# Expert mixing and the linear layer as one pipeline of five groups behind the expert loop, the bias as a third product on TensorE

## The chip, the cores and the metric

The kernel runs on one core of one Trainium2 chip. The metric is the device time of one execution in microseconds (us). Engines are named as in the profile: PE is TensorE, DVE is VectorE, ACT is ScalarE, POOL is GpSimd, SP is SyncE, which issues most DMAs.

## What is computed

A graph of 3125 nodes with 256 features goes through two layers. Each layer adds a graph part and an expert part to `x`. The places that matter here, from the reference:

```python
x = x + _L0_gnn_ref(_layernorm(x), edge_index, ...)
# layer 0, expert part: attention over 32768 edges gives scores, two of four experts per node
w = jax.nn.softmax(topk_s, axis=-1)
for ei in range(NUM_EXPERTS):
    g = jnp.where(topk_i == ei, w, 0.0).sum(-1)
    hh = jax.nn.gelu(x @ W1[ei] + b1[ei], approximate=False)
    out = out + g[..., None] * (hh @ W2[ei] + b2[ei])
# layer 1, graph part: a linear layer on the normalised rows, scaled by norm, then 50000 edges
x = h @ W.T + b
x = norm * x
msg = x[src]
agg = jax.ops.segment_sum(msg, dst, num_segments=h.shape[0])
return agg * norm
```

Here `h` is the row-wise layernorm of the updated `x`. The last part (layer 1, experts) is not touched.

## The kernel before

All 3125 rows lie in SBUF as `X`, 25 tiles of 128 rows (`NT`), which are handled as 5 groups (`NG`) of 5 tiles (`GT`). The stages run one behind the other, each as a block in which every engine has its own list of instructions and semaphores join them: a sort, a message pass over the 50000 edges (`mp0`), the GIN layer, the attention stage, the mixing, the linear stage, a second message pass (`mp1`), an add, and the last experts.

**The expert loop** (second block of `stage_gat`) does two jobs in lockstep. It has 20 steps (`STEPS`), one for each group `g` and expert `e`. PE forms the hidden layer of the group's 5 tiles (L1487, four blocks `m`), ACT applies Gelu to each block (L1330), PE forms the output tile by tile (L1501), and DVE copies each out of PSUM with the bias added into `yo` (L1428), which SP stores to HBM (`y_d`, L1290). Beside it each step handles 14 slots (`STEP`) of 128 sorted edges: POOL gathers the source rows, one indirect DMA a slot, into the half of `gat_gs` that step n+2 will read (L1305); ACT hands it the indices (`put`, L1312, behind Gelu of block 1); DVE builds one-hots (L1351, L1358); PE looks up destination values (L1457, between the hidden blocks) and sums the messages (L1470, between the output tiles); DVE computes scores (`scores`, L1367 to L1373), which wait for the gathers and stand ahead of the step's first copy, and adds the sums (`add_up`, L1385, 14 additions on addresses read from registers). 20 x 14 slots hold the 280 that can be needed.

**The mixing** (third block of `stage_gat`) starts when the loop has ended. DVE computes the gates in a chain of 32 small operations (L1540 to L1579). Each group's four expert outputs are loaded back from HBM (L1627) and multiplied into `X`: groups 0 to 2 by DVE (L1588, 20 operations a group), groups 3 and 4 by ACT (product, L1621) and POOL (sum, L1606). DVE takes the row statistics (L185).

**The linear stage** (`stage_lin`) follows behind a barrier: the moments of all 25 tiles at once (L197 to L205), then per tile normalise on DVE (L214), two transposes on PE (L227), a copy on ACT (L1695), two products on PE (L1722), a bias row times `norm` on ACT (L1686), and product times `norm` plus that row on DVE (L1676). SP stores each group to `rows_table` (L1655), from which `mp1` gathers. POOL clears the accumulator `acc` (L1660).

Of the kernel before, what the change touches and what calls it, by code (L numbers as in the profile page):

```python
# [18 lines left out]
P = 128  # L19
# [42 lines left out]
STEPS = NG * NE  # L62
GSLOTS = ET2 + NT - 1
STEP = -(-GSLOTS // STEPS)
GSLOTS = STEPS * STEP
# [29 lines left out]
def build(nc, a, out):  # L95
# [22 lines left out]
    with ctx:  # L118
# [18 lines left out]
        valid = sb("valid", [P, 2])  # L137
        X = sb("X", [P, NT, D])
# [16 lines left out]
        gat_bkt = sb("gat_bkt", [1, STEPS * WORDS], i32)  # L155

        def stage_consts():
            s_iota, s_c = sem("iota_made"), sem("const_step")
            with nc.sbuf_tensor("iota_i", [P, P], i32) as iota_i, nc.sbuf_tensor("pidx_i", [P, 1], i32) as pidx_i, \
# [8 lines left out]
                def _(dve):  # L168
# [3 lines left out]
                    nc.vector.memset(eps_col[:, :], EPS)  # L172
                    nc.vector.memset(valid[:, :], 1.0)
# [357 lines left out]
        class EdgeSort:  # L531
# [4 lines left out]
            def __init__(self, t, table, place):  # L536
# [14 lines left out]
                self.at_f = t("es_at_f", [1, STEPS, 4 * WORDS])  # L551
# [482 lines left out]
        def stage_gat(acc):  # L1034
# [5 lines left out]
            with tmp:  # L1040
# [17 lines left out]
                td_turned = u("gat_td_turned", [NT, DW, P])  # L1058
                td_slot = u("gat_td_slot", [P, PARTS, DW, GSLOTS], bf16)
                td_rest = u("gat_td_rest", [P, DW, GSLOTS])  # L1060
# [13 lines left out]
                with nc.psum_tensor("gat_pre", [P, 8, 512], f32) as pre, nc.Block() as block:  # L1074
# [84 lines left out]
                    def _(act):  # L1159
# [30 lines left out]
                        nc.scalar.copy(td_turned[:, :, :].rearrange("p (b w) r -> p b (w r)", b=2), pre[0:NT, 3:5, :]).then_inc(s_tc, 1)  # L1190
# [49 lines left out]
                gs = u("gat_gs", [P, 2 * STEP, TW])  # L1240
# [3 lines left out]
                msg = u("gat_msg", [P, STEP, TW])  # L1244
                parts = u("gat_parts", [P, 2, STEP, PARTS, TW], bf16)
                drow = u("gat_drow", [P, 2, STEP * P], bf16)
                hot = u("gat_hot", [P, 2 * STEP, P], bf16)
                hot_t = u("gat_hot_t", [P, 2 * STEP, P], bf16)
                dst_now = u("gat_dst_now", [P, STEP, DW])
                td_now = u("gat_td_now", [P, 2, PARTS, DW, STEP], bf16)  # L1250
# [3 lines left out]
                for k in range(2 * STEP):  # L1254
                    done[k] += 16 * (STEPS // 2)
# [5 lines left out]
                s_a, s_g, s_y = sem("ex_hidden"), sem("ex_gelu"), sem("ex_out")  # L1261
                s_ye, s_u, s_free = sem("ex_out_copied"), sem("ex_stored"), sem("ex_out_free")
                share = lambda n, k: range(n * k // 4, n * (k + 1) // 4)

                with nc.psum_tensor("gat_acc", [P, 512], f32) as ps, nc.psum_tensor("gat_gd", [P, 512], f32) as pd, \
# [8 lines left out]
                    def _(sp):  # L1274
# [9 lines left out]
                        def group(g, final):  # L1284
                            for e in range(NE):
                                if not (final and e >= NE - 2):
                                    sp.wait_ge(s_hot, g * NE + (e + 1))
                                    rows(e, g * NE + (e + 2))
# [3 lines left out]
                                sp.sem_inc(s_free, 1)  # L1292

                        with sp.Fori(0, NG - 1) as g:
                            group(g, False)
                        group(NG - 1, True)

                    @block.gpsimd
                    def _(pool):
                        with pool.Fori(0, NG) as g:  # L1300
                            for e in range(NE):
                                pool.wait_ge(s_ix, g * NE + (e + 1))
                                pool.sem_inc(s_begun, 1)
                                for k in tiles(e):
                                    pool.indirect_dma_start(  # L1305
                                        out=gs[:, k, :], out_offset=None, in_=srct_d,
                                        in_offset=bass.IndirectOffsetOnAxis(ap=ix[:, k:k + 1], axis=0)).then_inc(src_sem[k], 16)

                    @block.scalar
                    def _(act):  # L1310
# [13 lines left out]
                        def group(g, final):  # L1324
                            for e in range(NE):
                                n = g * NE + e
                                act.wait_ge(s_y, g * (NE * GT) + (e * GT + 1))
                                for m in range(KF):
# [3 lines left out]
                                    if m == 1 and not (final and e >= NE - 2):  # L1332
                                        act.wait_ge(s_msg, n + 1)
                                        put(e, (n + 2) * STEP)
                                if not (final and e == NE - 1):
                                    weights(e + 1, n + 1)

# [3 lines left out]

                    @block.vector
                    def _(dve):
                        V = nc.vector
                        dve.sem_inc(s_ye, 1)
# [60 lines left out]

                        for e in range(2):
# [4 lines left out]
                        for q in range(PARTS):  # L1412
                            split(0, q)

                        def group(g, final, first=False):
                            for e in range(NE):
                                n = g * NE + e
                                more, ahead = not (final and e == NE - 1), not (final and e >= NE - 2)
                                if first and e == 0:
                                    dve.sem_inc(s_add, 1)  # L1420
                                else:
                                    add_up(n - 1, n + 1)
                                if more:
                                    scores(e + 1, n + 1, g * 32 + 16 * ((e + 1) // 2 + 1))
                                dve.wait_ge(s_free, n + 1)
                                for k in range(GT):
                                    dve.wait_ge(s_y, g * (NE * GT) + (e * GT + k + 2))
                                    V.tensor_tensor(yo[:, e % 2, k * D:(k + 1) * D], p2[:, (e * GT + k) % 2, 0:D], b2[:, e, :],  # L1428
                                                    ALU.add).then_inc(s_ye, 1)
                                    if k == 0 and more:  # L1430
                                        one_hots(e + 1, n + 1)
                                    if k == 1 and ahead:
                                        dve.wait_ge(s_gd, n + 1)
                                        lookups(e, n + 2, g * 32 + 16 * (e // 2 + 2))
                                    if k == 2 and more:
                                        messages(e + 1, n + 1)
                                        split(e + 1, 0)
                                    if k == 3 and more:
                                        for q in range(1, PARTS):
                                            split(e + 1, q)  # L1440

                        dve.wait_ge(s_exw, WLOADS)
                        group(0, False, True)
                        with dve.Fori(1, NG - 1) as g:
                            group(g, False)
                        group(NG - 1, True)
                        add_up(STEPS - 1, STEPS + 1)

                    @block.tensor
                    def _(pe):  # L1450
# [28 lines left out]
                        def group(g, final):  # L1479
                            for e in range(NE):  # L1480
                                last_step = final and e == NE - 1
                                for m in range(KF):
# [8 lines left out]
                                    if not last_step:  # L1491
# [4 lines left out]
                                pe.wait_ge(s_g, g * (NE * KF) + ((e + 1) * KF + 1))  # L1496
                                for k in range(GT):
                                    v = e * GT + k
                                    pe.wait_ge(s_ye, g * (NE * GT) + max(v, 1))
                                    for c in range(KF):  # L1500
                                        last = nc.tensor.matmul(p2[:, v % 2, 0:D], hh[:, c, k * P:(k + 1) * P], w2[:, c, e, :],  # L1501
                                                                start=(c == 0), stop=(c == KF - 1))
                                    last.then_inc(s_y, 1)
                                    if k < 4:
# [4 lines left out]
                        group(NG - 1, True)  # L1509
                loop.close()  # L1510


                agg = t("gat_agg", [P, NT, HK])
# [543 lines left out]
```

## Time and profile before

| | us |
|---|---|
| runs (three) | 2179.38, 2183.58, 2182.82 |
| their median | 2182.82 |
| the profiled execution | 2183.98 |
| its span | 2182.0 |
| PE busy in the span | 1657.3 (76%) |
| DVE busy | 1166.8 (53%) |
| ACT busy | 785.3 (36%) |
| POOL busy | 1139.8 (52%) |

The span is the time from the first to the last instruction of the profiled execution, and every stretch below is in us from its start. Busy times are sums over all stages, so they do not say what bounds one of them.

### The profile page before, as it was taken

How to read it: one execution, taken by the hardware profiler on the slowest of the kernel's cores; microseconds unless marked ns; L12 is line 12 of the kernel's file. 1: busy time of each engine (PE TensorE's matmuls, PEld its weight loads, DVE VectorE, ACT ScalarE, POOL GpSimd, SP SyncE). 2: the span in 40 equal slices, each digit the busy share in tenths (PEclk: the TensorE clock that was granted, in tenths of full speed). 3: DMA queues.
4: the chain of work that ended last, by engine and by line, in shares of the span. 5: the costliest groups of instructions: out<-in, count | busy, mean ns of one | idle time of the engine just before them, and what ended most of it. 6: DMA issues, size and time to landing. Idle time of an engine off the chain costs nothing. (4 is left out here: it accounts for less than half of the span.)

```text
span 2182.0 us, 29284 instructions
## 1 busy us (share of the span) xinstructions
PE 1657.3 (76%) x6376; PEld 1037.2 (48%) x6376; DVE 1166.8 (53%) x3370; ACT 785.3 (36%) x2185; POOL 1139.8 (52%) x1141
## 2 busy tenths in 40 slices
PE   0367777777779874999999920788988999845998
PEld 0145544444444562777777720433333343324776
DVE  6666655555544432554555569555555555574434
ACT  0069998888716252223223222400000000012221
POOL 1477777777720005776676404277777777730000
PEclk9789999999999856999999965856556555657999
DMA  4233333333320111222222351233333333321000
GB/s 138 58 104 106 104 105 104 105 105 104 106 41 2 61 33 31 66 53 69 60 57 69 51 223 37 89 106 105 104 106 105 105 106 104 105 41 44 24 12 23
DMA packets 89571, 172.90 MB, mean 79 GB/s; under 512 B 29879, under 2 KB 53032, under 8 KB 89512
## 3 DMA queue, kind: packets, MB, share of 16 engines
q0 software_dynamic: 49280, 113.04, 19.8%
q1 hardware_dynamic: 40232, 59.23, 8.0%
q8 instruction: 18, 0.29, 0.1%
q14 instruction: 41, 0.34, 0.1%
HBM read 148.59 MB, written 23.60 MB: 79 GB/s over the span
## 5 line engine op out<-in xcount | busy, mean ns | idle before, releaser
L774 POOL DMA_INDIRECT mp_rows<-rows_table,mp_idx x840 | 811.1, 966 | 325.6 <-issue 278.3
L823 PE MATMUL mp_ps<-mp_rows,mp_hot 128*128 128x257 f32 x1680 | 734.1, 541 | 227.8 <-DMA mp_rows<-rows_table,mp_idx 170.8
L823 PEld LDWEIGHTS mp_ps<-mp_rows,mp_hot 128*128 128x128 f32 x1680 | 338.5, 242 | 613.0 <-DMA mp_rows<-rows_table,mp_idx 392.2
L807 DVE TENSOR_TENSOR acc<-acc,mp_ps 128x257 f32 x840 | 355.6, 423 | 345.6 <-PE mp_ps L823 190.3
L1305 POOL DMA_INDIRECT gat_gs<-gat_src_table,gat_ix x280 | 287.4, 1026 | 138.3 <-issue 81.8
L793 DVE TENSOR_SCALAR mp_hot<-iota,mp_drel 128x128 f32<-128x128 f32 x864 | 209.4, 305 | 126.8 <-issue 122.0
L749 ACT COPY mp_drel<-slot_dst 128x3 f32 (+1 forms) x280 | 52.1, 186 | 539.8 <-PE mp_ps L823 452.5
L1501 PE MATMUL ex_ps<-ex_w,ex_hh 128*128 128x256 f32 x800 | 199.2, 392 | 19.2 <-ACT ex_hh L1330 15.5
L1487 PE MATMUL ex_ps<-acc,H 128*128 (+1 forms) x640 | 192.3, 447 | 0.1
L1501 PEld LDWEIGHTS ex_ps<-ex_w,ex_hh 128*128 128x128 f32 x800 | 144.9, 191 | 38.7 <-issue 15.0
L681 PE MATMUL es_table<-es_cum,es_onehot 128*128 128x280 f32 x520 | 144.8, 401 | 0.0
L666 ACT ACTIVATE es_dist<-iota_q,es_q_neg 128x280 f32<-128x280 f32 x260 | 135.0, 519 | 26.0 <-PE es_table L681 26.0
L1487 PEld LDWEIGHTS ex_ps<-acc,H 128*128 128x128 f32 x640 | 120.2, 195 | 41.3 <-issue 2.4
L672 ACT ACTIVATE es_onehot<-es_span,es_key,es_key_neg 128x128 f32<-128x128 f32 x260 | 126.2, 485 | 20.6 <-issue 20.6
L1385 DVE TENSOR_TENSOR gat_sums<-gat_sums,gat_acc 128x20 f32 x280 | 49.1, 175 | 124.8 <-issue 124.8
L674 ACT ACTIVATE es_cum<-es_dist 128x280 f32<-128x280 f32 x260 | 109.2, 420 | 0.0
L681 PEld LDWEIGHTS es_table<-es_cum,es_onehot 128*128 128x128 f32 x520 | 99.2, 191 | 19.3
L668 ACT ACTIVATE es_span<-iota,es_r_neg 128x128 f32<-128x128 f32 x260 | 100.3, 386 | 0.0
L1330 ACT ACTIVATE ex_hh<-ex_ps,ex_b 128x640 f32<-128x640 f32 x80 | 63.5, 794 | 100.1 <-PE ex_ps L1487 100.1
L1156 POOL PARTITION_ALL_REDUCE gat_gall<-gat_gmax x1 | 0.4, 391 | 188.3 <-DVE gat_gmax L1129 188.3
L1913 PE MATMUL moe_ps<-moe_ht,moe_w 128*128 x320 | 88.6, 438 | 9.9 <-ACTq L1932 9.9
L1926 PE MATMUL moe_ps<-moe_w,moe_hh 128*128 128x256 f32 x400 | 87.6, 380 | 4.8 <-ACT moe_hh L1939 4.8
(376 smaller groups left out, 1625.6 us busy)
## 6 DMA issues: line engine op xcount, KB each, us to landing
mp_rows<-rows_table,mp_idx POOLq DMA_INDIRECT x840, 2.7
expert_outputs<-ex_yo SPq DMA_DIRECT2D x20, 640.0 KB, 3.1
gat_yst<-expert_outputs SPq DMA_DIRECT2D x4, 2560.0 KB, 22.8
gat_drow<-gat_dst_rows SPq DMA_DIRECT2D x20, 448.0 KB, 3.6
gat_gs<-gat_src_table,gat_ix POOLq DMA_INDIRECT x280, 2.4
rows_table<-H SPq DMA_DIRECT2D x5, 640.0 KB, 3.9
rows_table<-lin_out SPq DMA_DIRECT2D x5, 640.0 KB, 3.3
X<-in_x SPq DMA_DIRECT2D x1, 3072.0 KB
```

The lines of the kernel that those rows point to most:

```text
L666: nc.scalar.activation(self.dist[:, w + j, :], iota_q[:, :], ACT.Abs, bias=self.q_neg[:, bass.ds(n * SETS + j, 1)])
L668: nc.scalar.activation(self.span[:, w + j, :], iota[:, :], ACT.Abs, bias=self.r_neg[:, bass.ds(n * SETS + j, 1)])
L672: nc.scalar.activation(self.row_hot[:, z + j, :], self.span[:, w + j, :], ACT.Relu, bias=self.key[:, bass.ds(n * SETS + j, 1)], scale=self ...
L674: last = nc.scalar.activation(self.slot_hot[:, z + j, :], self.dist[:, w + j, :], ACT.Relu, bias=1.0, scale=-1.0)
L681: last = nc.tensor.matmul(self.table[:, 0:GSLOTS], self.row_hot[:, z + j, :], self.slot_hot[:, z + j, :], start=False, stop=False, skip_gr ...
L774: pool.indirect_dma_start(out=rows[:, k, 0:D], out_offset=None, in_=rows_d, in_offset=bass.IndirectOffsetOnAxis(ap=idx[:, k:k + 1], axis=0 ...
L793: last = nc.vector.tensor_scalar(hot[:, k, :], iota[:, :], drel[:, k:k + 1], None, ALU.is_equal)
L807: last = nc.vector.tensor_tensor(to, to, ps[:, (u % 2) * UNIT + k, 0:RW], ALU.add)
L823: last = nc.tensor.matmul(ps[:, (u % 2) * UNIT + k, 0:RW], hot[:, u * UNIT + k, :], rows[:, u * UNIT + k, :], start=True, stop=True)
L1305: pool.indirect_dma_start(out=gs[:, k, :], out_offset=None, in_=srct_d, in_offset=bass.IndirectOffsetOnAxis(ap=ix[:, k:k + 1], axis=0)).th ...
L1487: last = nc.tensor.matmul(p1[:, m % 2, n, 0:HN], w1[:, c, e, m * P:(m + 1) * P], HT[:, c, bass.ds(g * GN + n * HN, HN)], start=(c == 0), s ...
L1501: last = nc.tensor.matmul(p2[:, v % 2, 0:D], hh[:, c, k * P:(k + 1) * P], w2[:, c, e, :], start=(c == 0), stop=(c == KF - 1))
```

## The change

- **Fewer edge steps.** The edges take 18 steps (`ESTEPS`) in place of 20, with 16 slots each in place of 14 (288 in all). The last two expert steps have no edge work. The temporary tiles of the edge work are carved out of one room, `gat_edge_room`.
- **PE's wait.** The output of a step's first tile waits for each Gelu block by itself, no longer for all four ahead of it.
- **Gates in the loop.** DVE computes the gates between the copies of expert 2 of the last group (L1554 to L1579) and ahead of those of expert 3 (L1582 to L1602), and mixes group 0 there as well (L1614). The last group's outputs stay in SBUF (`y_first`, `yo`) and are not stored.
- **Loads back.** SP loads group 0 when the edge work no longer needs the room, then groups 2 and 3, and group 1 into group 0's place once that is mixed.
- **One pipeline.** The groups come in the order 0, 2, 4, 3, 1 (`MIXED`). For each, DVE does 20 mixing operations, the row statistics, the moments (7 small operations on 5 columns), and behind ACT's square root the reciprocal and the shift. ACT normalises the 5 tiles (L1441), copies the transposed tiles (L1420), multiplies the products by `norm` into `lin_out` (L1429), and clears a fifth of `acc` (L1450). PE transposes (L231) and forms three products a tile: `ones` times the bias row (L1782), and the two of before (L1784). ACT and POOL no longer mix, POOL no longer clears `acc`, and `stage_lin` is gone.

```diff
+ESTEPS = STEPS - 2
+ELAST = ESTEPS - (NG - 1) * NE
-STEP = -(-GSLOTS // STEPS)
+STEP = -(-GSLOTS // ESTEPS)
...
+                        sp.wait_ge(s_hot, ESTEPS)
+                        sp.wait_ge(s_gd, ESTEPS)
+                        sp.wait_ge(s_mv, ESTEPS * PARTS)
+                        reload(0)
+                        sp.wait_ge(s_mm, ESTEPS + 1)
+                        reload(2)
+                        sp.wait_ge(s_a, STEPS * KF)
+                        reload(3)
+                        sp.wait_ge(s_mixed, GT)
+                        reload(1)
...
+                                if final and e == ELAST:
+                                    act.wait_ge(s_sq, 1)
+                                    nc.scalar.activation(s1[:, :, :], s1[:, :, :], ACT.Sqrt).then_inc(s_q, 1)
...
+                        for q, g in enumerate(MIXED):
+                            sl = slice(g * GT, (g + 1) * GT)
+                            act.wait_ge(s_lmv, q + 1)
+                            nc.scalar.activation(rstd[:, sl], mv[:, sl, 1], ACT.Sqrt).then_inc(s_lsd, 1)
+                            act.wait_ge(s_lnr, q + 1)
+                            for k in range(GT):
+                                s, i = q * GT + k, g * GT + k
+                                if q:
+                                    act.wait_ge(s_lt, s - GT + 1)
+                                nc.scalar.activation(lin_h[:, k, :], X[:, i, :], ACT.Identity, bias=nmr[:, i:i + 1],
+                                                     scale=rstd[:, i:i + 1]).then_inc(s_lh, 1)
+                                if k:
+                                    staged(s - 1)
+                                if k >= 2:
+                                    finish(q, k - 2)
+                            staged((q + 1) * GT - 1)
+                            for k in range(GT - 2, GT):
+                                finish(q, k)
+                            nc.scalar.activation(acc[:, q * per:(q + 1) * per], zero_col[:, 0:1].to_broadcast([P, per]), ACT.Copy)
...
+                        for q in range(1, NG):
+                            for e in range(NE):
+                                mix(MIXED[q], e)
+                            row_sums(q)
+                            moments(q)
+                            shifts(q)
...
-                                pe.wait_ge(s_g, g * (NE * KF) + ((e + 1) * KF + 1))
                                 for k in range(GT):
                                     v = e * GT + k
                                     pe.wait_ge(s_ye, g * (NE * GT) + max(v, 1))
                                     for c in range(KF):
+                                        if k == 0:
+                                            pe.wait_ge(s_g, g * (NE * KF) + (e * KF + c + 2))
...
+                        for s in range(NT):
+                            if s % GT == 0:
+                                turn(s)
+                            if s % GT < GT - 1:
+                                turn(s + 1)
+                            pe.wait_ge(s_lc, s + 1)
+                            if s >= 4:
+                                pe.wait_ge(s_lo, s - 3)
+                            nc.tensor.matmul(py[s % 4], ones[0:1, :], lin_b[0:1, :], start=True, stop=False)
+                            for c in range(KD):
+                                last = nc.tensor.matmul(py[s % 4], lin_t[:, s % GT, c * P:(c + 1) * P], lin_wt[:, c, :],
+                                                        start=False, stop=(c == KD - 1))
+                            last.then_inc(s_ly, 1)
```

On DVE, before, behind the last `add_up` of the loop (the names: `gat_agg` and `gat_den` are sums of the attention, `gat_gate` the gates, `gat_yst` and `H` the loaded outputs):

```order
L1577 TENSOR_REDUCE gat_s<-gat_gate 128x25
L1578 RECIPROCAL gat_s<-gat_s 128x25
L1579 TENSOR_TENSOR gat_gate<-gat_gate,gat_s 128x100
L1588 SCALAR_TENSOR_TENSOR X<-H,gat_gate,X 128x256 x20
L185 BN_STATS stats<-X 128x6 x5
L1588 SCALAR_TENSOR_TENSOR X<-gat_yst,gat_gate,X 128x256 x20
L185 BN_STATS stats<-X 128x6 x5
L1588 SCALAR_TENSOR_TENSOR X<-gat_yst,gat_gate,X 128x256 x20
L185 BN_STATS stats<-X 128x6 x15
```

On DVE, now, in the last expert step (L1520 is the copy out of PSUM, five a step):

```order
L1601 RECIPROCAL gat_s<-gat_s 128x25
L1602 TENSOR_TENSOR gat_gate<-gat_gate,gat_s 128x100
L1614 SCALAR_TENSOR_TENSOR X<-gat_edge_room,gat_gate,X 128x256 x15
L1520 TENSOR_TENSOR ex_yo<-ex_ps,ex_b 128x256
L1614 SCALAR_TENSOR_TENSOR X<-gat_edge_room,gat_gate,X 128x256 x5
L1520 TENSOR_TENSOR ex_yo<-ex_ps,ex_b 128x256
L1642 BN_STATS stats<-X 128x6 x5
L1520 TENSOR_TENSOR ex_yo<-ex_ps,ex_b 128x256
L1625 TENSOR_TENSOR stats<-stats 128x5
```

The gates and the first group's mixing stand between copies on which PE's next output tile waits.

On ACT, now, the first twelve rows of one group of the pipeline (`gat_hot_room` holds the normalised tiles, `ex_hh` the transposed ones, `ex_w` the finished rows; PE's products lie in `ex_ps`, `gat_acc` and `gat_gd`):

```order
L1435 ACTIVATE rstd<-mv 128x5
L1441 ACTIVATE gat_hot_room<-X,gat_nmr,rstd 128x256 x2
L1420 COPY ex_hh<-ex_ps 128x256
L1441 ACTIVATE gat_hot_room<-X,gat_nmr,rstd 128x256
L1420 COPY ex_hh<-ex_ps 128x256
L1429 ACTIVATE ex_w<-ex_ps,norm 128x256
L1441 ACTIVATE gat_hot_room<-X,gat_nmr,rstd 128x256
L1420 COPY ex_hh<-ex_ps 128x256
L1429 ACTIVATE ex_w<-ex_ps,norm 128x256
L1441 ACTIVATE gat_hot_room<-X,gat_nmr,rstd 128x256
L1420 COPY ex_hh<-ex_ps 128x256
L1429 ACTIVATE ex_w<-gat_acc,norm 128x256
```

Three kinds of tile work are on ACT's one queue, and the next group's square root stands behind all of them and behind the clearing.

## Rows read from the trace of the kernel before

**Rows 1.** Busy time by stage: core, stretch, length, PE, PEld, DVE, ACT, POOL; clock, DMA.

```profile
112.00:612.00 500.00, 369.12 (x1365) 240.44 (x1364) 278.09 (x850) 416.61 (x1304) 378.47 (x400) 0.99 0.36 105
...
832.00:1271.00 439.00, 401.50 (x2560) 309.16 (x2560) 212.61 (x645) 120.20 (x157) 287.38 (x280) 0.97 0.24 57
...
1352.00:1400.00 48.00, 31.65 (x152) 24.58 (x152) 28.07 (x63) 24.45 (x57) 5.45 (x1) 0.88 0.23 76
```

**Rows 2.** The group of the loop's gathers: busy, mean ns, idle before it and releasers.

```profile
L1305 POOL DMA_INDIRECT gat_gs<-gat_src_table,gat_ix x280 | 287.4, 1026 | 138.3 <-issue 81.8 <-ACT gat_ix L1312 56.5
```

**Rows 3.** Timeline of one steady step: start us, us, engine, line, what, [idle <-releaser].

```profile
961.93 2.32 PE L1487 MATMUL ex_ps<-acc,H 128*128 x8
...
968.32 0.94 POOL L1305 DMA_INDIRECT gat_gs<-gat_src_table,gat_ix  x1 [2.32 <-ACT gat_ix L1312]
...
971.41 0.79 ACT L1330 ACTIVATE ex_hh<-ex_ps,ex_b 128x640 f32<-128x640 f32 x1 [1.56 <-PE ex_ps L1487]
...
972.33 1.99 PE L1501 MATMUL ex_ps<-ex_w,ex_hh 128*128 128x256 f32 x8 [0.78 <-ACT ex_hh L1330]
...
982.47 2.32 PE L1487 MATMUL ex_ps<-acc,H 128*128 x8
```

**Rows 4.** Timeline of the loop's start.

```profile
832.33 1.19 POOL L1305 DMA_INDIRECT gat_gs<-gat_src_table,gat_ix  x1 [23.60 <-ACT gat_ix L1312]
...
850.46 0.94 POOL L1305 DMA_INDIRECT gat_gs<-gat_src_table,gat_ix  x1 [0.30 <-issue]
...
852.84 0.51 DVE L1367 TENSOR_REDUCE gat_dst_now<-gat_gd 128x112 f32<-128x336 f32 x1 [13.48 <-DMA gat_gs<-gat_src_table,gat_ix]
...
872.34 3.46 PE L1501 MATMUL ex_ps<-ex_w,ex_hh 128*128 128x256 f32 x8 [3.58 <-DVE ex_yo L1428]
```

**Rows 5.** Timeline from the loop's last copy to the finished gates.

```profile
1271.35 0.42 DVE L1428 TENSOR_TENSOR ex_yo<-ex_ps,ex_b 128x256 f32<-128x256 f32 x1 [1.69 <-PE ex_ps L1501]
...
1280.33 0.58 DVE L1540 TENSOR_TENSOR gat_agg<-gat_ts,gat_self 128x400 f32<-128x400 f32 x1 [0.31 <-PEq L1267]
...
1295.47 0.26 DVE L1579 TENSOR_TENSOR gat_gate<-gat_gate,gat_s 128x100 f32<-128x100 f32 x1
```

**Rows 6.** Timeline of the mixing on VectorE, groups 0 and 1.

```profile
1295.97 8.49 DVE L1588 SCALAR_TENSOR_TENSOR X<-H,gat_gate,X 128x256 f32<-128x256 f32 x20 [0.24 <-DVE gat_gate L1579]
...
1306.34 29.21 DVE L1588 SCALAR_TENSOR_TENSOR X<-gat_yst,gat_gate,X 128x256 f32<-128x256 f32 x20
```

**Rows 7.** Timeline of the linear stage and the first work behind it.

```profile
1357.98 2.09 ACT L1686 ACTIVATE lin_bn<-lin_b,norm 128x256 f32<-128x256 f32 x5
...
1360.38 2.07 PE L1722 MATMUL lin_py<-lin_wt,lin_stt 128*128 128x256 f32 x4 [0.23 <-ACT lin_stt L1695]
...
1371.22 1.03 PE L1722 MATMUL lin_py<-lin_wt,lin_stt 128*128 128x256 f32 x4
...
1371.34 0.48 DVE L1676 SCALAR_TENSOR_TENSOR lin_out<-lin_py,norm,lin_bn 128x256 f32 x1 [0.28 <-PE lin_py L1722]
...
1400.24 0.19 ACT L749 COPY mp_drel<-slot_dst 128x3 f32<-128x3 f32 x1 [3.31 <-PEq L1647]
```

**Rows 8.** Timeline of one group of five tiles in the attention stage.

```profile
778.25 0.20 ACT L1179 ACTIVATE rstd<-mv 128x5 f32<-128x5 f32 x1
...
778.90 1.09 ACT L1184 ACTIVATE ex_hh<-X,gat_nmr,rstd 128x256 f32<-128x256 f32 x2 [0.45 <-DVE gat_nmr L1118]
...
780.90 0.37 ACT L1171 COPY acc<-gat_pre 128x256 f32<-128x256 f32 x1 [0.90 <-PE gat_pre L227]
...
780.98 1.73 DVE L1106 BATCH_NORM_STATS2 stats<-X 128x6 f32<-128x256 f32 x5
...
783.50 0.17 DVE L1115 SCALAR_TENSOR_TENSOR mv<-stats 128x5 f32<-128x5 f32 x1
```

**Rows 9.** Busy time and granted clock: that group, then the linear stage.

```profile
780.00:785.00 5.00, 4.96 (x25) 4.56 (x24) 3.38 (x14) 2.87 (x7) 0.00 (x0) 0.50 0.00 0
...
1365.00:1396.00 31.00, 25.95 (x133) 20.15 (x131) 18.35 (x46) 18.55 (x44) 0.00 (x0) 1.00 0.24 85
```

More of the change, by code:

```diff
@@ new lines, in stage_gat @@
+                room, at = {}, GT * D
+                for v, w in small:
+                    room[v] = hot_room[:, at:at + NT * w].rearrange("p (t w) -> p t w", w=w)
+                    at += NT * w
+                agg, den, sc, rank = (room[v] for v, _ in small)
+                s1 = u("gat_s1", [P, NT, 1])
+                over = u("gat_over", [P, 2, NT, NE, NE])
+                before = u("gat_before", [P, NE, NE])
+                gate = u("gat_gate", [P, NT, NE])
+                by_tile = lambda ap: ap.rearrange("p (t d) -> p t d", d=D)
@@ L1405, in split, with copy_out, edge_step @@
                                 dve.drain()
+                        def copy_out(g, e, k, to):
+                            dve.wait_ge(s_y, g * (NE * GT) + (e * GT + k + 2))
+                            V.tensor_tensor(to[:, k * D:(k + 1) * D], p2[:, (e * GT + k) % 2, 0:D], b2[:, e, :],
+                                            ALU.add).then_inc(s_ye, 1)
+                        def edge_step(g, e, more, ahead, first=False):
+                            n = g * NE + e
+                            if first:
+                                dve.sem_inc(s_add, 1)
+                            else:
+                                add_up(n - 1, n + 1)
+                            if more:
+                                scores(e + 1, n + 1, g * 32 + 16 * ((e + 1) // 2 + 1))
+                            last_group = not ahead
+                            if not last_group:
+                                dve.wait_ge(s_free, n + 1)
+                            for k in range(GT):
+                                copy_out(g, e, k, y_first[:, e, :] if last_group else yo[:, e % 2, :])
+                                if k == 0 and more:
+                                    one_hots(e + 1, n + 1)
+                                if k == 1 and ahead:
+                                    dve.wait_ge(s_gd, n + 1)
+                                    lookups(e, n + 2, g * 32 + 16 * (e // 2 + 2))
+                                if k == 2 and more:
+                                    messages(e + 1, n + 1)
+                                    split(e + 1, 0)
+                                if k == 3 and more:
+                                    for q in range(1, PARTS):
+                                        split(e + 1, q)
@@ L1413, in _ @@
                             split(0, q)
-                        def group(g, final, first=False):
+                        dve.wait_ge(s_exw, WLOADS)
+                        for e in range(NE):
+                            edge_step(0, e, True, True, first=(e == 0))
+                        with dve.Fori(1, NG - 1) as g:
                             for e in range(NE):
[L1417 to L1447, printed above, removed]
+                                edge_step(g, e, True, True)
+                        g = NG - 1
+                        for e in range(ELAST):
+                            edge_step(g, e, e < ELAST - 1, False)
@@ L1480, in group @@
                             for e in range(NE):
-                                last_step = final and e == NE - 1
+                                more = not (final and e >= ELAST - 1)
                                 for m in range(KF):
@@ L1490, in group @@
                                     last.then_inc(s_a, 1)
-                                    if not last_step:
+                                    if more:
                                         if m == 0:
```

420 lines of the change are left out of this document (206 added, 214 removed).

## The prediction

> **What bounds the kernel now.** I read the busy times by stage first, since the totals mix stages with different limits. In the first message pass [rows 1] POOL issues 400 gathers in 500 us, one each 1.25 us, and nothing there is removed. In the expert loop [rows 1] PE is busy 401.5 of 439 us, so the loop is PE's. Behind it the engines take turns. The loop's last copy is at 1271.35, the gates begin at 1280.33 and end at 1295.7 [rows 5]. DVE mixes from 1295.97 on [rows 6], the linear stage runs from 1352 [rows 1], and the second message pass begins at 1400.24 [rows 7]. So 128 us lie between the last copy of the loop and the second pass, in which PE works for 32. That stretch is what the change rebuilds, and the loop is what pays for it.
>
> Next I read one step of the loop. It runs from 961.93 to 982.47, 20.5 us: 9.5 us of hidden blocks, then 0.96 us in which the output waits for the fourth Gelu (971.41 plus 0.79, then 972.33), then 10.1 us of output tiles, 2.03 each [rows 3]. POOL has room in it: it waits 2.32 us for indices [rows 3]. Over the loop 280 gathers are busy 287.4 us with 81.8 us of issue between them, 369.2 / 280 = 1.319 us each, and another 56.5 us is waiting for indices [rows 2].
>
> **The edges in 18 steps of 16.** PE's step loses the 0.96 us and gains two slots of small products, some 0.2 us, and so would take 19.8 us. POOL's becomes 16 x 1.319 = 21.1 us. I conclude that **the edge steps pass from PE to POOL**: indices for the set after next are handed over some 6 us into a step, and POOL is then still busy with the set before, so its waits go and its gathers set the pace. 288 x 1.319 = 380 us from the first gather at 832.33 [rows 4], plus 0.5 us that I allow for tables of 288 columns in place of 280 in the stages ahead. In the first message pass the wider tables are hidden behind POOL: ACT is busy 416.6 of 500 us there and can grow by 3% at most [rows 1]. The last gather starts at 1211. From such a start to the scores it is 2.4 us (850.46 to 852.84) [rows 4], the scores and the copy behind them take 2.2, and three output tiles 6.1, so edge step 17 (the last) begins on PE at 1222. The bounds: 0.94 + 0.31 = 1.25 us a gather, if none were slowed (20 us less, and PE at 19.8 us a step is then the bound at nearly the same point), and 1.52 us, if the waits for indices stayed ((369.2 + 56.5) / 280, 58 us more). I take 1.319, which holds the slow gathers and none of the waits.
>
> **The last two expert steps.** Step 17 takes PE 19.6 us, to 1241.6. In the two behind it PE needs 38 us, but DVE has more to do: a last copy (0.8), 16 additions into the sums (1271.8 to 1280.0 for 14 on DVE, so 9.4), the gates (15.4), ten copies of 0.42, group 0's 20 mixing operations (8.5), its statistics and moments (780.98 to 783.67, so 2.7), square root and shift (0.65) [rows 5, 6, 8]. Together 41.6 us, so PE waits some 3 us for copies and group 0's shift is ready at 1283.2. Before, the gates alone ended at 1295.7. The loads back are in time: the first is issued as the last messages are split, near 1220, and needed near 1262; the others have 30 us and more. ACT's table loads lie in its waits. If group 0's load were late, everything behind would move by as much.
>
> **The pipeline.** For one group DVE needs 8.5 + 2.7 + 0.65 = 11.9 us, its mixing at 0.425 us an operation as in group 0 [rows 6]. The 29.21 us of group 1 are no measure: POOL was adding beside it, and no longer does. The chain over ACT and PE is longer. The first product starts some 1.6 us after the shift (two normalisations in 1.09, a transpose, a copy of 0.37) [rows 8]. Four product records, one tile, take 1.03 us at the high clock and 2.07 at the low [rows 7]; the third product makes six records of them, 1.55 and 3.1 us a tile. A contraction of one row could be cheaper than one of 128; between nothing and the full price I take the full, as its columns are the same 256. The clock is the open point. PE idles 3 us and more between groups. In the loop's start an idle of 3.58 us was followed by eight products in 3.46 us, where eight take 1.99 otherwise [rows 4, 3], and the linear stage began at the low of the two levels (1.2 GHz) and held the high one (2.4 GHz) from 1365 on [rows 7, 9]. So I cost one and a half tiles of each group cold: 1.6 + 1.5 x 3.1 + 3.5 x 1.55 + 0.5 for the last multiply = 12.2 us. Then ACT clears 1285 columns, which at the 0.79 us for 640 [rows 3] is 1.6 us, and only then takes the next square root, 0.65 us to the shift. **A group takes 14.4 us**, four of them 57.6, and the last ends 12.2 after its shift: 1283.2 + 57.6 + 12.2 = 1353.0. From the last row finished to 1400.24 it was some 4 us (ACT's queue stood idle for the last 3.31 of them), which stays [rows 7], and the barrier that stood ahead of the linear stage, some 0.8 us, now stands here. The second pass begins at 1357.8 in place of 1400.24, **42.4 us earlier**. Behind it nothing changes.
>
> ACT multiplies rows in place of DVE. It took 2.09 us for five such multiplications, 0.42 each, where DVE's operation takes 0.48 [rows 7], so I cost the move at 0.42 us a tile, in PE's shadow. The Trainium skill, "ScalarE: Activation LUTs", Rules for kernel authors, speaks against it: multiplications belong on VectorE, up to about three times faster in bf16. Were ACT three times slower than DVE here, 1.44 us a tile, the five tiles of a group would cost 5 us more on ACT's queue, 25 us in all; the trace shows no such ratio for float32 rows of 256.
>
> **The sum** against the profiled execution: 2183.98 - 42.4 = 2141.6 us. It stands 1.2 us above the median of the runs, so I forecast 2141.
>
> **The rivals.**
> - *The low clock in every group.* The attention stage has the same form, groups of five tiles, and in it PE was busy 4.96 of 5 us at a granted clock of 0.50 [rows 9]. For it: the pauses recur. Against it: its products are of 16 columns, and the linear stage's of 256 rose to the high level within 5 us. A group is then 1.6 + 15.5 + 0.5 + 1.6 + 0.65 = 19.9 us, 5.5 more for each of five: 2169. The Trainium skill, "TensorE: Matmul & The Clock Gate", section HAM oscillation, describes such a kernel, bursts between waits thrown back to the low clock each time; the 3.46 us above agree with it.
> - *The high clock throughout.* If the pauses turn out shorter, a group is 12.1 us, DVE's 11.9 nearly the bound: 2.3 less for each of five, 2130.
> - *Bare gathers.* If 16 gathers a step are not slowed by DVE, the loop is 20 us shorter: 2121.
> - *The gathers keep their waits, and the kernel is slower.* If the indices come late for sets of 16 too (the hand-over sits behind ACT's second Gelu, and ACT's behind PE), each gather costs 1.52 us and the loop is 58 us longer: 2199. It decides from 1.319 + 42.4 / 288 = 1.47 us a gather on. Against it: POOL fell behind its indices already with 14 in the first steps, and waits once a set at most.
> - *The overlap fails in the last steps.* A load or ACT's Exp comes late, PE stands while DVE waits: some 8 to 10 us, 2150.
>
> **How the numbers follow.** My forecast with its small errors (a group between 13 and 16 us, a gather between 1.30 and 1.35) has 0.60. The low clock has 0.18, the high clock 0.06, bare gathers 0.03, the late steps 0.08, the waits for indices 0.05. The range of 2126 to 2168 holds my case, the high clock, the late steps and most of the way to the low clock, and leaves out the two gather cases and its end. A measurement can tell 0.2%, 4.4 us, from no change. Faster than that: 0.94. Within it: 0.01. Slower: 0.05.
>
> **What would show it.** Right: the gathers' row at 288 with almost no wait for indices and their span near 380 us; PE waiting for DVE's copies in every edge step; the shift of group 0 near 1283; shifts 14 to 15 us apart, with PE's first products of a group near 0.5 us a record and its last near 0.26; the second pass starting near 1358. Wrong: gathers that still wait, shifts 12 or 20 us apart, or a second pass, add or last stage of another length than before.

## The result, and the profile after

The changed kernel takes **2172.04 us** (median of 4 runs, 2170.3 to 2172.89) where the kernel before took 2183.20 in the same session: a ratio of 0.9948, with a 95% interval of 0.993 to 0.9966. That is 11 us faster, against the 42 I had forecast, and outside my range on the slow side. The profiled execution has a span of 2171.1 us.

First the edge steps. The view of groups by line shows the gathers and the output products of the changed kernel:

```profile
L1369 POOL DMA_INDIRECT gat_edge_room<-gat_src_table,gat_ix x288 | 297.1, 1032 | 111.4 <-issue 84.1 <-ACT gat_ix L1380 27.3
...
L1752 PE MATMUL ex_ps<-ex_w,ex_hh 128*128 128x256 f32 x800 | 201.1, 396 | 25.6 <-DVE ex_yo L1520 25.6
```

The waits for indices have gone, as forecast: 27.3 us are left of 56.5 [rows 2]. Ahead of the first gather stand 24.0 of them now and stood 23.6 before [rows 4], so inside the steps 3.3 us are left of 32.9. PE waits instead, 25.6 us for DVE's copies. Next the timeline, from PE's last wait in the edge steps to the first work of the second message pass. Each L1637 row is the shift of a group, the start of its work on ACT and PE:

```profile
1201.56 3.78 PE L1752 MATMUL ex_ps<-ex_w,ex_hh 128*128 128x256 f32 x8 [5.11 <-DVE ex_yo L1520]
...
1214.91 0.94 POOL L1369 DMA_INDIRECT gat_edge_room<-gat_src_table,gat_ix  x1 [0.30 <-issue]
...
1221.12 0.56 DVE L1478 TENSOR_REDUCE gat_edge_room<-gat_gd 128x128 f32<-128x384 f32 x1 [1.69 <-DMA gat_edge_room<-gat_src_table,gat_ix]
...
1229.44 9.12 PE L1737 MATMUL ex_ps<-acc,H 128*128 128x320 f32 x32
...
1287.21 0.17 DVE L1637 SCALAR_TENSOR_TENSOR gat_nmr<-mv,rstd 128x5 f32<-128x5 f32 x1
...
1300.45 0.16 DVE L1637 SCALAR_TENSOR_TENSOR gat_nmr<-mv,rstd 128x5 f32<-128x5 f32 x1
...
1301.30 1.18 PE L231 MATMUL ex_ps<-ident,gat_hot_room 128*128 128x128 f32 x4 [2.92 <-ACT gat_hot_room L1441]
...
1319.61 0.47 ACT L1429 ACTIVATE ex_w<-ex_ps,norm 128x256 f32<-128x256 f32 x1 [2.68 <-PE ex_ps L1784]
1319.98 1.26 ACT L1450 ACTIVATE acc<-zero_col 128x1285 f32<-128x1285 f32 x1
1321.14 0.20 ACT L1435 ACTIVATE rstd<-mv 128x5 f32<-128x5 f32 x1
1321.38 0.19 DVE L1636 RECIPROCAL rstd<-rstd 128x5 f32<-128x5 f32 x1 [9.42 <-ACT rstd L1435]
1321.60 0.17 DVE L1637 SCALAR_TENSOR_TENSOR gat_nmr<-mv,rstd 128x5 f32<-128x5 f32 x1
...
1363.90 0.17 DVE L1637 SCALAR_TENSOR_TENSOR gat_nmr<-mv,rstd 128x5 f32<-128x5 f32 x1
...
1383.06 0.47 ACT L1429 ACTIVATE ex_w<-ex_ps,norm 128x256 f32<-128x256 f32 x1 [2.68 <-PE ex_ps L1784]
...
1388.11 0.19 ACT L753 COPY mp_drel<-slot_dst 128x3 f32<-128x3 f32 x1 [3.42 <-PEq L114]
```

The first two shifts are 13.2 us apart, the next three gaps are 21.15 us each (1300.45, 1321.60, 1342.75, 1363.90). In each of these DVE stands still for 9.42 us: its moments are ready, but ACT takes the square root only when it has finished the rows that PE makes, and cleared. The second pass starts at 1388.11 in place of 1400.24 [rows 7], 12.1 us earlier, and from there to the end it is 783.0 us where it was 781.8. So all of the loss against the forecast but 1.2 us lies ahead of the second pass.

How slowly PE works shows in the busy time and granted clock of each group (length, PE, PEld, DVE, ACT, POOL; clock last but two):

```profile
1287.00:1299.00 12.00, 10.59 (x44) 6.47 (x42) 10.76 (x29) 6.46 (x16) 0.00 (x0) 1.00 0.43 171
1302.00:1319.00 17.00, 17.00 (x38) 9.85 (x37) 9.52 (x29) 4.85 (x12) 0.00 (x0) 0.50 0.00 0
1323.00:1340.00 17.00, 17.00 (x38) 9.98 (x38) 9.67 (x30) 4.85 (x12) 0.00 (x0) 0.50 0.00 1
```

The first group runs at the high level (2.4 GHz), left over from the loop. Group 2, the second in the order, and all behind it run wholly at the low one (1.2 GHz), although PE is busy 17.00 of 17 us. Between the two lies a pause of 2.92 us on PE (the row at 1301.30). A tile there, in the timeline:

```profile
1306.04 1.22 PE L1782 MATMUL gat_acc<-gat_turn_room,ones 1*128 1x256 f32 x2
...
1307.18 2.08 PE L1784 MATMUL gat_acc<-gat_turn_room,ex_hh 128*128 128x256 f32 x4
...
1309.05 0.63 PE L231 MATMUL ex_ps<-ident,gat_hot_room 128*128 128x128 f32 x2
...
1309.62 1.22 PE L1782 MATMUL gat_gd<-gat_turn_room,ones 1*128 1x256 f32 x2
```

The product of one row takes 1.22 us for its two records, 3.58 us lie from tile to tile. In the linear stage before, the clock had risen within 5 us of its first products [rows 7, 9], and it stayed up with PE busy 25.95 of 31 us [rows 9]. Nothing of the kind happens here in 17 us of unbroken work. The profile alone does not say why. Two theories stood against each other: **A**, the product of one row keeps the clock at its low level; **B**, the pause between groups does, whatever the products are.

### The profile page after: what moved, and what is told of

It is laid out like the page before. It is cut to its first block and busy times, and to the rows that moved or that the text cites. A ratio compares the mean times of both kernels' runs of the same rounds, so it can differ in the third digit from the quotient of the medians.

```text
span 2171.1 us, 29148 instructions
## 1 busy us (share of the span) xinstructions
PE 1730.7 (80%) x6456; PEld 1069.2 (49%) x6456; DVE 1138.6 (52%) x3373; ACT 783.9 (36%) x2168; POOL 1118.8 (52%) x1140
## 5 line engine op out<-in xcount | busy, mean ns | idle before, releaser
L827 PE MATMUL mp_ps<-mp_rows,mp_hot 128*128 128x257 f32 x1680 | 747.6, 549 | 211.8 <-DMA mp_rows<-rows_table,mp_idx 156.2
L827 PEld LDWEIGHTS mp_ps<-mp_rows,mp_hot 128*128 128x128 f32 x1680 | 343.5, 245 | 607.0 <-DMA mp_rows<-rows_table,mp_idx 404.0
L1369 POOL DMA_INDIRECT gat_edge_room<-gat_src_table,gat_ix x288 | 297.1, 1032 | 111.4 <-issue 84.1
L1752 PE MATMUL ex_ps<-ex_w,ex_hh 128*128 128x256 f32 x800 | 201.1, 396 | 25.6 <-DVE ex_yo L1520 25.6
L685 PE MATMUL es_table<-es_cum,es_onehot 128*128 128x288 f32 x520 | 148.7, 409 | 0.0
L670 ACT ACTIVATE es_dist<-iota_q,es_q_neg 128x288 f32<-128x288 f32 x260 | 136.8, 526 | 23.8 <-PE es_table L685 23.6
L678 ACT ACTIVATE es_cum<-es_dist 128x288 f32<-128x288 f32 x260 | 111.0, 427 | 0.0
L685 PEld LDWEIGHTS es_table<-es_cum,es_onehot 128*128 128x128 f32 x520 | 99.4, 191 | 21.1
```

The source lines that it names most:

```text
L670: nc.scalar.activation(self.dist[:, w + j, :], iota_q[:, :], ACT.Abs, bias=self.q_neg[:, bass.ds(n * SETS + j, 1)])
L685: last = nc.tensor.matmul(self.table[:, 0:GSLOTS], self.row_hot[:, z + j, :], self.slot_hot[:, z + j, :], start=False, stop=False, skip_gr ...
L827: last = nc.tensor.matmul(ps[:, (u % 2) * UNIT + k, 0:RW], hot[:, u * UNIT + k, :], rows[:, u * UNIT + k, :], start=True, stop=True)
L1369: pool.indirect_dma_start(out=gs[:, k, :], out_offset=None, in_=srct_d, in_offset=bass.IndirectOffsetOnAxis(ap=ix[:, k:k + 1], axis=0)).th ...
```

## The experiments

### Without the third product

```diff
-nc.tensor.matmul(py[s % 4], ones[0:1, :], lin_b[0:1, :], start=True, stop=False)
 for c in range(KD):
-    ... start=False, stop=(c == KD - 1))
+    ... start=(c == 0), stop=(c == KD - 1))
```

> The changed kernel without the one-row product, so the linear layer's bias is left out of the rows. In the changed kernel the groups 1 to 4 ran wholly at a granted clock of 0.50 and their shifts were 21.15 us apart. Theory A: it is the product of one row that keeps the clock at its low level, since PE was busy 19 us on end in each group without a rise, where the linear stage of the kernel before rose within 4 us. Then each group rises soon after its start and shifts come 12 to 13 us apart (DVE's 11.5 and the square root become the bound): total 2134 to 2140. Theory B: it is the pause of 3 us between groups, whatever the products: all groups stay low, each loses only five one-row products of 1.22 us, shifts 15.0 us apart: total near 2146.

Measured: 2135.72 us (4 runs; ratio to the kernel before 0.9785, 0.9769 to 0.9802). Busy time and clock in the second group of the order:

```profile
1301.00:1303.00 2.00, 2.00 (x7) 1.25 (x7) 1.93 (x6) 1.32 (x4) 0.00 (x0) 0.50 0.00 0
1303.00:1305.00 2.00, 2.00 (x9) 1.59 (x7) 1.93 (x6) 0.99 (x3) 0.00 (x0) 0.65 0.00 0
1305.00:1307.00 2.00, 2.00 (x12) 1.46 (x11) 1.92 (x6) 1.86 (x6) 0.00 (x0) 1.00 0.00 0
```

The timeline of the shifts in the same run:

```profile
1311.91 0.17 DVE L1637 SCALAR_TENSOR_TENSOR gat_nmr<-mv,rstd 128x5 f32<-128x5 f32 x1
...
1335.93 0.17 DVE L1637 SCALAR_TENSOR_TENSOR gat_nmr<-mv,rstd 128x5 f32<-128x5 f32 x1
```

The group starts at the low level, and the clock rises some 4 us after its first transposes at 1300.75. Two group distances take 24.02 us, 12.01 each: DVE's own chain. A's numbers hold, B's 15.0 us and 2146 do not. But the work was also less, so the next run keeps its amount.

### The same product over 128 rows

```diff
-nc.tensor.matmul(py[s % 4], ones[0:1, :], lin_b[0:1, :], start=True, stop=False)
+nc.tensor.matmul(py[s % 4], ident[:, :], lin_b[:, :], start=True, stop=False)
```

The bias stands in every one of the 128 rows of `lin_b`, so identity by bias gives the same sum.

> The changed kernel with the bias as a product over all 128 rows (identity by the bias that stands in every row) in place of one row: the same number of records of the same columns. Theory A (the one row keeps the clock low): the clock rises some 3 to 5 us into each group, shifts 14 to 16 us apart, total 2143 to 2151. Theory B (the pauses, or three products of any kind): nothing changes, shifts 21.1 us apart, total 2172.

Measured: 2142.44 us (4 runs; 0.9809, 0.9793 to 0.9826), **30 us below the changed kernel** for an edit of one line that makes PE's contraction longer. Busy time and clock in the second group:

```profile
1305.00:1307.00 2.00, 2.00 (x6) 1.41 (x5) 1.93 (x6) 1.03 (x3) 0.00 (x0) 0.50 0.00 0
1307.00:1313.00 6.00, 6.00 (x29) 5.02 (x29) 5.78 (x15) 3.20 (x9) 0.00 (x0) 0.88 0.00 0
```

Its shift and the next:

```profile
1303.32 0.17 DVE L1637 SCALAR_TENSOR_TENSOR gat_nmr<-mv,rstd 128x5 f32<-128x5 f32 x1
...
1316.27 0.17 DVE L1637 SCALAR_TENSOR_TENSOR gat_nmr<-mv,rstd 128x5 f32<-128x5 f32 x1
```

The pause ahead of this group was longer than in the changed kernel (PE idle 4.68 us against 2.92), and the clock still rose. The shifts are 12.95 us apart, where A had said 14 to 16 and B 21.1. B is out. A's own numbers were too high, the total (2143 to 2151) by less than 1 us. Next, the wait of DVE for the square root behind this group, the pause ahead of the fourth group, and the clock from that pause on:

```profile
1316.04 0.19 DVE L1636 RECIPROCAL rstd<-rstd 128x5 f32<-128x5 f32 x1 [1.21 <-ACT rstd L1435]
...
1329.99 0.93 PE L231 MATMUL ex_ps<-ident,gat_hot_room 128*128 128x128 f32 x4 [2.88 <-ACT gat_hot_room L1441]
...
1328.00:1340.00 12.00, 8.25 (x40) 6.53 (x40) 10.58 (x30) 8.40 (x18) 0.00 (x0) 1.00 0.18 62
```

With a cold start in the group, DVE waits 1.21 us in place of 9.42. And a pause does not always cost the clock: PE idled 2.88 us ahead of the third group and again ahead of the fourth. Behind the first of these pauses the clock was at 0.58 on average from 1318 to 1322, behind the second it stayed at 1.00. What decides between the two is open.

### One row, and 128 rows, in the kernel before

If the row count is the cause it must work in the old stage too, where nothing else of the change is present. Both runs add one product a tile to the linear stage of the kernel before; they add the bias twice.

```diff
+nc.tensor.matmul(py[:, k, 0:D], ones[0:1, :], br[0:1, :], start=True, stop=False)   # run 1
+nc.tensor.matmul(py[:, k, 0:D], ident[:, :], br[:, :], start=True, stop=False)      # run 2
 for c in range(KD): ... start=False, stop=(c == KD - 1))
```

> The kernel before with one added product a tile in its linear stage, one row of ones by the bias (the bias is so added twice); no other edit. Theory A: the granted clock of that stage stays at 0.50 to its end, 25 tiles of some 3.6 us in place of 1.4 and a stage 50 us longer: 2230 to 2240. Theory B: the clock rises near 1363 as in the kernel before, the added products cost 0.52 to 0.69 us a tile, 13 to 17 us at most: 2190 to 2200.

> The kernel before with the same added product a tile in its linear stage as in the run with one row of ones (2239.6, granted clock 0.50 to the end of the stage), but over 128 rows: identity by the bias. The bias is again added twice. Theory A (it is the single row that keeps the clock low): the clock rises near 1363 and stays, the added product costs 0.52 to 0.6 us a tile: 2190 to 2198. Rival (any third product, by its order or its length): near 2239 again.

Measured, one run each and in two sessions: 2239.55 us with one row (the kernel before in that session 2182.89), 2196.21 with 128 rows (2185.97). The linear stage with one row:

```profile
1360.00:1450.00 90.00, 86.31 (x192) 49.90 (x191) 19.68 (x48) 19.10 (x47) 0.00 (x0) 0.50 0.08 29
```

A piece of the same stage with 128 rows:

```profile
1366.00:1380.00 14.00, 11.65 (x58) 9.15 (x57) 6.62 (x16) 6.62 (x16) 0.00 (x0) 1.00 0.14 49
```

Both came out within A's numbers. The same place, the same order, the same 256 columns: 25 products of one row cost 57 us over the kernel before, 25 of 128 rows cost 10. Runs of the kernel before lie within some 8 us of each other (2179.38 to 2187.64), so one run of each is enough for this difference, and the pair settles A. Only 1 row and 128 rows were tried; at what count between them the clock begins to rise, and why, is open.

### The pauses filled, the one row kept

```diff
 last.then_inc(s_ly, 1)
+if s % GT == GT - 1 and s < NT - 1:
+    for _ in range(7):
+        nc.tensor.matmul(p1[:, 0, 0, D:2 * D], ident[:, :], lin_b[:, :], start=True, stop=True)
```

> The changed kernel with seven further products of 128 rows by 256 columns on PE behind the last tile of groups 0 to 3, into columns of PSUM that nobody reads: 3.6 us at the high clock, so the pause in which the clock fell (1298.4 to 1301.3) is filled. Theory B: the clock never falls, shifts 13.2 us apart as the first two, total near 2141. Theory A in the form that the one-row product hinders only the rise: the same. Theory A in the form that it also lets the clock fall while it is high: the clock falls inside a group and the total is 2150 or more, above 2172 if the added products run at the low clock (7.2 us each group).

Measured: 2140.97 us (one run). The pipeline of this kernel, whole:

```profile
1287.00:1350.00 63.00, 61.99 (x261) 41.56 (x259) 45.52 (x140) 36.45 (x83) 0.00 (x0) 1.00 0.21 76
```

The clock never falls, with the one-row products in every tile. So what lets it fall is the pause; what the single row hinders is the rise after it. The filling products are of 128 rows themselves and could help to hold the clock, but the first group of the changed kernel held 1.00 for 12 us without any. The pause and the one-row products both have to be there for the loss of 30 us, and either remedy gives it back. The 28 added products cost nothing that shows, since PE was waiting.

### Who finishes the rows

On top of the product over 128 rows, DVE multiplies the rows, one behind each expert's mixing and two behind the last:

```diff
-finish(q, k)                      # ScalarE, behind the copies of its tile
+for e in range(NE):
+    mix(MIXED[q], e)
+    finish(q - 1, e)              # VectorE: tensor_scalar(py, norm, mult)
```

> The bias as a product over 128 rows, and the rows of the linear layer multiplied by DVE in place of ScalarE, one behind each expert's mixing of the next group. With the clock risen, DVE sets the distance of the shifts, so the five multiplications of 0.4 to 0.5 us lengthen each of four groups by 2.0 to 2.5 us: total 2150 to 2153 against 2142. If ACT's chain were the bound and DVE had room: 2142 or less.

Measured: 2158.61 us (4 runs; 0.9874, 0.9859 to 0.9889), 16 us slower than with ScalarE where I expected 8 to 11. The two kernels ran in different sessions; by their ratios to the kernel before it is 14. Two shifts of it, and the first multiplication between them:

```profile
1321.42 0.17 DVE L1626 SCALAR_TENSOR_TENSOR gat_nmr<-mv,rstd 128x5 f32<-128x5 f32 x1
...
1326.46 0.48 DVE L1688 TENSOR_SCALAR ex_w<-gat_acc,norm 128x256 f32<-128x256 f32 x1 [2.71 <-PE gat_acc L1786]
...
1338.27 0.17 DVE L1626 SCALAR_TENSOR_TENSOR gat_nmr<-mv,rstd 128x5 f32<-128x5 f32 x1
```

They are 16.85 us apart, 3.9 more than 12.95. Five multiplications are 0.48 each, 2.4 us. The first of them stands in DVE's queue behind one expert's mixing, but its product is not ready: DVE idles 2.71 us for it. Against these 5.1 us the 1.2 us are saved that DVE waited for ACT's square root. In the changed kernel as it is, with 9.42 us of DVE idle in each group, this half of the change should show little; that is argued, not run. It is worth 14 to 16 us once the clock is high.

### The clearing in pieces

The product over 128 rows again, and the clearing of 1285 columns at a group's end cut into 257 behind each finished tile:

```diff
 nc.scalar.activation(lin_out[:, q % 2, k, :], py[s % 4], ACT.Copy, scale=norm[:, i:i + 1]).then_inc(s_lo, 1)
+nc.scalar.activation(acc[:, s * RW:(s + 1) * RW], zero_col[:, 0:1].to_broadcast([P, RW]), ACT.Copy)
...
-nc.scalar.activation(acc[:, q * per:(q + 1) * per], zero_col[:, 0:1].to_broadcast([P, per]), ACT.Copy)
```

> The bias as a product over 128 rows, and ScalarE's clearing of 1285 columns at the end of each group cut into five of 257 columns, one behind each finished row tile. In the run with the bias over 128 rows shifts came 12.75 us apart, in the run without a bias 12.3 us, which is DVE's own chain (mixing 8.5, statistics and moments 2.7, square root and shift 0.65). If the clearing of 1.26 us in ACT's chain is what stands above DVE's chain: shifts 12.3 us apart, the last group 1 us shorter, total 2137 to 2140 where the uncut form gave 2142. If the pieces delay the copies that PE waits for: 2142 to 2146.

Measured: 2138.16 us (5 runs, 2137.1 to 2142.17; 0.9787, 0.9774 to 0.98). Its shifts in the timeline, from the third on, and DVE's wait ahead of the third:

```profile
1313.52 0.19 DVE L1636 RECIPROCAL rstd<-rstd 128x5 f32<-128x5 f32 x1 [1.30 <-ACT rstd L1436]
1313.75 0.17 DVE L1637 SCALAR_TENSOR_TENSOR gat_nmr<-mv,rstd 128x5 f32<-128x5 f32 x1
...
1325.76 0.17 DVE L1637 SCALAR_TENSOR_TENSOR gat_nmr<-mv,rstd 128x5 f32<-128x5 f32 x1
...
1337.92 0.16 DVE L1637 SCALAR_TENSOR_TENSOR gat_nmr<-mv,rstd 128x5 f32<-128x5 f32 x1
```

The last two gaps are 12.0 and 12.2 us, DVE's own chain. The gap ahead of them is 13.05 (from 1300.70), and there DVE waits 1.30 us for the square root although only a piece of 0.41 us is left to clear at the group's end. The step from 2142.4 to 2138.2 has the expected size, but little of it is the clearing's. The two profiled spans are 5.1 us apart, 2136.0 and 2141.1. Of these, 2.6 us lie ahead of the first shift (1287.46 against 1290.06), where the two kernels are alike; 0.6 lie in the four distances, 1.3 between the last shift and the second pass, and 0.6 behind that. So by these traces the cut clearing is worth some 2 us, less than the runs of one kernel differ (2138.08 to 2142.9 and 2137.1 to 2142.17): it is not shown by the totals. This kernel has the lowest median of those that compute the whole reference, some 34 us below the changed kernel.

### More work on POOL in the edge steps

```diff
 for k in tiles(e): pool.indirect_dma_start(...)
+for _ in range(3):
+    nc.gpsimd.memset(gat_sel[0:1, :], 0.0)
+    pool.drain()
```

> The changed kernel with three small memsets on POOL behind the 16 gathers of each edge step; what they take will be read from the trace (some 0.3 to 0.6 us each with the drains, 1 to 2 us a step). If the gathers are the bound of the edge steps, 18 steps become longer by just that, 15 to 35 us on the total of 2172. If PE or DVE is the bound and POOL has room, the total moves by less than 4 us.

Measured: 2242.17 us (one run), 70 us more than the changed kernel, where I had expected 15 to 35. Its gathers, one line's view:

```profile
L1369 POOL DMA_INDIRECT gat_edge_room<-gat_src_table,gat_ix x288: 941/947/2597, 832.2 to 1282.9; - x144
```

From the first to the last start it is 450.7 us where the changed kernel has 383.6: 67 us, or 3.7 a step, more than I had thought the memsets and drains would take (the memsets themselves are 0.33 us each). The total moves by nearly the same amount, 70 for 67 (the kernel before, run beside it, was itself 3 us longer than in the earlier runs). Nothing absorbs it: POOL is the bound of the edge steps.

## Why the prediction was wrong

The forecast had the second pass at 1357.8; it started at 1388.11, 30.3 us later. Step by step:

- **Edges in 18 steps: right in kind, 7 us short in size.** POOL sets the pace, the waits for indices are gone, and PE waits for copies. From the first gather to the last start it is 383.6 us for 287 distances, 1.337 us each where I took 1.319, and the last starts 3.9 us late. The scores follow 6.2 us behind it, not the 2.4 I had read at the loop's start [rows 4]. But the path that I drew from there is not the one that bound: PE does not wait for this set. Its last wait is one step earlier, 5.11 us up to 1201.56, for a copy that stands behind the scores of the set before. From there PE works without a wait to 1229.44, where edge step 17 begins, and not at 1222.
- **The rival of the waits: overpriced.** Of the 56.5 us of waiting that I spread over the gathers, 23.6 stand ahead of the first one [rows 4]. Without them it is (369.2 + 32.9) / 280 = 1.44 us a gather and 34 us more, not 58, and the kernel would still have been the faster one. It did not come.
- **The last two expert steps: right but for 3 us.** From 1248.4, where step 18 begins, to the shift of group 0 at 1287.21 it is 38.8 us, where I had counted 41.6. The loads back came in time. The shift is 4.0 us late, which is the 7.4 above less 3.4.
- **The clock in the pipeline: the step that failed.** I wrote "So I cost one and a half tiles of each group cold". Four of the five groups were cold from end to end. The linear stage before rose, and I put that down to its products of 256 columns and held it against the rival of the low clock; but its products also contract 128 rows, all of them. The change puts a product of one row into every tile, and the two runs in the kernel before show that this alone keeps the clock at its low level. Four distances of shifts came to 76.7 us in place of 57.6 (19.1 late), and the last group to 19.6 us in place of 12.2 (7.4 late).
- **The price of the one-row product: the full one, as I took it.** Two records take 1.22 us cold and 0.69 at the high level, where two over 128 rows take 1.22 and 0.60; I had allowed 1.03 and 0.52. What it costs beyond that, through the clock, was not in the sum.
- **ACT's multiplication:** 0.47 us a tile where I took 0.42; it lies in PE's shadow. Its clearing took 1.26 us where I took 1.6.
- **The end:** from the last row finished (1383.53) 4.6 us to the second pass, 4.8 forecast. Behind it the kernel is as it was, but for 1.2 us.

4.0 + 19.1 + 7.4 - 0.2 = 30.3. The rival of the low clock in every group, to which I gave 0.18, is what happened. It said 2169, close to the 2172 measured, with the cause wrong: it blamed the pauses alone, which the runs over 128 rows refute. Luck had a part in the number: the rival counted 5.5 us more in each of five groups, 27.5 in all, and what came was 26.5 (19.1 + 7.4) from four cold groups. Its group of 19.9 us left out the transposes that stand between the products on PE (0.63 us a tile); a group took 21.15. The run with 128 rows begins its second pass at about 1357, as the sum had said, but by errors that offset each other. Its first shift came at 1290.06, late by 7, of which 2.9 us are a difference between runs (1287.21 in the changed kernel, with the same work ahead of it). Its groups took 12.8 us and not 14.4: in the second of the order about one tile of products was cold, not one and a half, ACT's clearing held up the square root by 1.2 us and not 1.6, and the fourth group ran at the high level throughout.

The Trainium skill, "TensorE: Matmul & The Clock Gate", Part 1, ties the clock to how busy the engine has been. By that rule the clock would have risen in 17.00 us of unbroken work. Here it did not, and the measurement decides: with one-row products in every tile the clock stayed at 0.50, busy as PE was. The same page's section HAM oscillation describes bursts that waits throw back to the low clock. The traces agree in part: the clock fell after the pause of 2.92 us in the changed kernel and never fell with the pauses filled, but in the run over 128 rows it outlasted one pause of 2.88 us.

## What to carry to other kernels

A bias or any rank-one term as a product of one row looks free, and can cost the clock of everything around it: write it over all 128 rows (an identity by the broadcast vector), which here took 0.60 us for two records against 0.69. When the granted clock stays at 0.50 while PE is fully busy, look at how many rows the products contract, not only at the pauses. The row count need not be the only such cause: the attention stage was at 0.50 with PE busy 4.96 of 5 us [rows 9], and its products, of 16 columns between transposes, contract 128 rows. No run here looked into that. Before moving operations between engines to save their time, find which queue sets the distance of the groups, since the same move cost 14 to 16 us here with the clock high and, by the argument above, would cost little with DVE waiting.

## What the runs showed of the hardware

- One added product of one row a tile held the granted clock at 0.50 for the 90 us from 1360 to 1450, with PE busy 86.31 of them. Over 128 rows in the same place the clock was at 1.00 from 1366 on.
- At the high level the same one-row products do not bring the clock down: 63 us at 1.00 with one in each tile, as long as the pauses were filled.
- Two pauses of 2.88 us on PE in one execution had different ends: behind one the clock averaged 0.58 over 4 us, behind the other it stayed at 1.00 for 12 us.
- A product of one row and 256 columns is no shorter than one of 128 rows (0.69 against 0.60 us for two records at the high level, 1.22 against 1.22 at the low).
- A memset of 0.33 us with a drain, three times behind the 16 gathers of a step, lengthened POOL's step by 3.7 us, of which the three memsets are 1.0.
- Gathers took 2.4 us from issue to landing in the median, but 6.3 us in the last 40 us of the edge steps, and there they set when the scores could start.
